# The MLP's first layer by a quadratic form and inside the second, split row loads, and the table's fill ahead of all other transfers

## The chip, the cores and the metric

The kernel runs on one core of one Trainium2 chip. The metric is the device time of one execution in microseconds, lower is better. It is one launch from inputs in HBM to the output in HBM.

## What is computed

A graph with N = 50000 nodes of C = 64 channels and E = 25000 edges, sorted by destination. Two residual blocks follow each other, each on relu(layernorm(x)). The change touches only the part of the second block that needs nothing of the nodes, a small MLP on the edges' three attributes:

```python
x = x + spline_block(relu(layernorm(x)), src, dst, edge_attr_2)   # two spline convolutions, K = 5, max over edges
h = relu(layernorm(x))
d = gelu(layer_norm(edge_attr_3 @ Wd1 + bd1, g1, b1))             # [E, 3] @ [3, 64]
d = gelu(layer_norm(d @ Wd2 + bd2, g2, b2))                       # [E, 64] @ [64, 64]
logits = (h @ W1)[dst] - (h @ W2)[src] + d
a = exp(logits - segment_max(logits, dst)[dst]); a = a / segment_sum(a, dst)[dst]
out = x + segment_sum(a * ((h @ W3)[src] + d), dst)
```

## The kernel before

Everything is float32. Edges are laid out as 196 tiles of 128 (TILES), in groups of four tiles: 49 groups (G), 49 groups of 1024 nodes beside them. The MLP runs over 25 sets (MG) of eight tiles (MT). Each engine has its own program; the order between them is made of semaphores, written by hand. The program goes through these stages:

- **Row loads.** SP loads src, dst and dst shifted by one either way into rows_i, 13 DMAs (lines 408 to 428). ACT loads the attributes ea3 and ea2, six DMAs (656 to 663). Each array comes as 128 whole rows, then FULL1 = 67 whole rows, then a rest of 40 edges; one of SP's has 127 rows. Then ACT loads 16 pieces of Wd1 (block diagonal, line 667), and Wd2, the scales and bd2 (671 to 675). All 19 row DMAs count into s_rows.
- **Preparation.** DVE, ACT's fill and POOL's weight loads wait for s_rows. DVE makes row numbers and run marks (1171 to 1186); PE turns 18 pieces (911) and DVE keeps them as columns (1191): srcI, dstI, outI, thirdI, vcol and E3x, which holds the three attributes and a 1 for each edge. SP writes the run marks begins_d and ends_d to HBM (432 to 436).
- **The fill.** ACT zeroes one third of the table T1, 50000 rows of 272 B, by one DMA from the tile zero (704), once the rows are there. POOL waits for it (s_zero) before its first scatter into T1, in conv 1.
- **MLP, first layer** (m1), 25 sets: ACT copies a set of E3x (714), PE turns it (923), ACT keeps it in nhT (720), PE multiplies it with Wd1 (929), DVE copies the product to DT (1265), ACT squares it (728), DVE sums (1218). Then one root and one reciprocal over all edges (733, 1226). ACT's hat weights of the splines (691 to 698) and DVE's set_up, with the centring of Wd2 and bd2, lie inside.
- **MLP, second layer** (m2), sets 0 to 18: DVE norms a set (1231), PE turns it in four pieces (939), ACT takes the gelu (742), PE multiplies with Wd2 in four pieces (952), DVE adds bd2 into DT (1281), ACT squares (747), DVE sums (1218). Sets 19 to 24 run between the convolutions, where conv 2 waits for the stores and scatters of conv 1.
- **conv 1, conv 2, the last gelu, attention**, which the change leaves as they are.

PSUM banks 0 and 1 take what is turned, 2 and 3 the products, each in turn. Queues: SP's DMAs are q1, ACT's q10, POOL's q0 in the profile. The lines that order the fill and the rows:

```python
            act.wait_ge(s_rows, ROW_LOADS)
            act.dma_start(T1z[0], zero[0:ZP, :].unsqueeze(1).broadcast_to([ZP, N // ZP, U])).then_inc(s_zero, 16)
...
            for g in (0, 1):
                gidx1(Group(None, g))
```

## Time and profile before

| | us |
|---|---|
| median of 3 runs | 1865.17 (1861.17 to 1870.98) |
| the profiled execution, its own time | 1864.15 |
| span of its trace | 1862.4 |
| busy PE / PE weight loads / DVE | 1541.3 / 997.8 / 1483.0 |
| busy ACT / POOL | 736.3 / 1260.4 |

The page cuts the span into 40 slices. In slices 2 and 3 the granted TensorE clock is 5 and 8 tenths, elsewhere mostly 8 or 9. Most of the span belongs to the convolutions and the attention; the stages above end at 141.5 us.
### The profile page before, as it was taken

To read this page: it belongs to the slowest core of one execution; us is meant where nothing else is said; L and a number is where in the kernel's file an instruction comes from. 1 tells how busy PE (TensorE), PEld (TensorE's weight loads), DVE (VectorE), ACT (ScalarE), POOL (GpSimd) and SP (SyncE) were. 2 spreads that over 40 slices of the span, in tenths; PEclk is the share of its full clock that TensorE was granted. 3 is DMA by queue.
4 is the path that set the end of the run, shared out by engine and by line. 5 is a ranking of instruction groups with operands and counts; after the bars stand their busy time and mean duration, and the time that the engine had idled before them with its cause. 6 is when DMAs were issued, how large, how long until landed. Compare 5 with 4: busy or idle time off the path is not lost.

```text
span 1862.4 us, 34017 instructions
## 1 busy us (share of the span) xinstructions
PE 1541.3 (83%) x7745; PEld 997.8 (54%) x7745; DVE 1483.0 (80%) x2831; ACT 736.3 (40%) x1841; POOL 1260.4 (68%) x1207
## 2 busy tenths in 40 slices
PE   2977888888888878999999999996776777677764
PEld 1264556665666546777777777774333333333332
DVE  3588999999999967999989989986766666666664
ACT  2463333333333323323323323235554455554443
POOL 4004777777777757777767767734577777777776
PEclk8588999999999988999999999998999899998897
DMA  5993544444444435888778777763233333323230
GB/s 97 146 123 65 105 104 100 104 104 104 105 99 105 103 64 163 236 238 230 225 221 227 232 228 228 222 175 79 62 78 65 66 66 66 66 70 65 64 69 18
DMA packets 408085, 232.10 MB, mean 125 GB/s; under 512 B 305989, under 2 KB 381958, under 8 KB 408046
## 3 DMA queue, kind: packets, MB, share of 16 engines
q1 hardware_dynamic: 311730, 151.97, 30.6%
q0 software_dynamic: 44864, 65.52, 16.4%
q10 hardware_dynamic: 51452, 14.18, 6.8%
q8 instruction: 14, 0.23, 0.1%
q14 instruction: 25, 0.20, 0.0%
HBM read 141.71 MB, written 92.64 MB: 126 GB/s over the span
## 4 chain that ended last, share of the span: by engine, by line
PE 30%; POOL 19%; issue 10%; DMA 2%; DVE 2%; ACT 1%; POOLq 0%; DVEq 0%; SPq 0%; ACTq 0%
PE bank L979 17%; POOL gath L581 10%; POOL out_dram L588 8%; PE bank L972 3%; PE bank L1021 2%; PE bank L1038 2%; PE bank L1010 1%; PE bank L999 1%; PE bank L1030 1%; PE bank L1047 1%; DMA gath<-M,gidx 1%; DMA arena<-T 1%; PE bank L939 1%; DVE arena L1231 0%; DMA T<-arena 0%
## 5 line engine op out<-in xcount | busy, mean ns | idle before, releaser
L979 PE MATMUL bank<-Wk,arena 128*128 128x320 f32 (+1 forms) x2352 | 655.1, 464 | 58.9 <-ACT arena L762 58.9
L979 PEld LDWEIGHTS bank<-Wk,arena 128*128 128x128 f32 (+1 forms) x2352 | 327.0, 189 | 304.8 <-issue 223.9
L581 POOL DMA_INDIRECT gath<-T,gidx x392 | 386.6, 986 | 147.3 <-issue 111.6
L581 POOL DMA_INDIRECT gath<-M,gidx x196 | 242.7, 1238 | 122.4 <-issue 58.2
L581 POOL DMA_INDIRECT gath<-in_x_dram,gidx x196 | 197.7, 1009 | 161.6 <-ACT gidx L679 102.8
L762 ACT ACTIVATE arena<-bank 128x256 f32<-128x256 f32 (+1 forms) x392 | 169.3, 432 | 308.7 <-PE bank L972 308.2
L588 POOL DMA_INDIRECT T<-srow,sidx x196 | 217.1, 1107 | 79.3 <-issue 66.7
L1347 DVE TENSOR_TENSOR arena<-bank,A 128x320 f32<-128x320 f32 x392 | 191.9, 490 | 64.4 <-PE bank L979 56.9
L588 POOL DMA_INDIRECT out_dram<-srow,sidx x196 | 200.8, 1025 | 61.1 <-issue 60.5
L972 PE MATMUL bank<-ident,arena 128*128 128x128 f32 x980 | 171.7, 274 | 10.7 <-DVE arena L1327 10.5
L972 PEld LDWEIGHTS bank<-ident,arena 128*128 128x128 f32 x980 | 124.4, 142 | 42.1 <-issue 7.5
L1339 DVE TENSOR_TENSOR_SCAN arena<-ends_cut,arena,bank 64x512 f32<-64x512 bf16 x98 | 123.9, 1264 | 0.3 <-PE bank L999 0.3
L1119 PE MATMUL bank<-lnq,means 128*128 128x512 f32 x98 | 56.2, 655 | 81.8 <-ACT lnq L891 81.8
L1100 PE MATMUL bank<-arena,Wqk 128*128 128x512 f32 x98 | 66.5, 766 | 52.7 <-DVE arena L1557 52.7
L1557 DVE SCALAR_TENSOR_TENSOR arena<-bank,arena 128x512 f32<-128x512 f32 x49 | 33.9, 692 | 87.8 <-ACT arena L898 87.8
L1021 PE MATMUL bank<-rootpair,nhT 128*128 128x128 f32 x784 | 103.5, 275 | 0.0
L1093 PE MATMUL bank<-DT,spread 128*128 (+1 forms) x392 | 102.3, 384 | 0.0
L1021 PEld LDWEIGHTS bank<-rootpair,nhT 128*128 128x128 f32 x784 | 95.4, 192 | 0.3
L875 ACT ACTIVATE arena<-bank 128x512 f32<-128x512 f32 x49 | 29.3, 597 | 163.5 <-PE bank L1110 163.5
L1327 DVE TENSOR_TENSOR arena<-lnc,a0r 128x320 f32<-128x320 f32 x196 | 93.8, 480 | 0.0
L779 ACT ACTIVATE arena<-bank 128x512 f32<-128x512 f32 x49 | 29.3, 597 | 154.5 <-PE bank L1030 154.5
L1093 PEld LDWEIGHTS bank<-DT,spread 128*128 128x128 f32 x392 | 72.8, 196 | 28.9 <-issue 23.4
(185 smaller groups left out, 2764.5 us busy)
## 6 DMA issues: line engine op xcount, KB each, us to landing
arena<-T SPq DMA_DIRECT2D x48, 816.0 KB
T<-arena SPq DMA_DIRECT2D x96, 272.0 KB
T<-zero ACTq DMA_DIRECT2D x1, 13281.2 KB, 114.8
B<-arena SPq DMA_DIRECT2D x49, 256.0 KB
arena<-B SPq DMA_DIRECT2D x49, 256.0 KB, 3.6
arena<-in_x_dram SPq DMA_DIRECT2D x48, 256.0 KB, 4.2
out_dram<-arena SPq DMA_DIRECT2D x48, 256.0 KB
begins_cut<-begins_d SPq DMA_DIRECT2D x49, 128.5 KB, 3.4
```

Of the source, the lines that this page charges most:

```text
L581: pool.indirect_dma_start(out=gath[slot][:, j, k, 0:width], out_offset=None, in_=table, in_offset=bass.IndirectOffsetOnAxis(gidx[slot][:, ...
L588: pool.indirect_dma_start(out=table, out_offset=bass.IndirectOffsetOnAxis(sidx[g.slot(SLOTS)][:, j:j + 1], 0), in_=srow[g.slot(SLOTS)][:, ...
L762: act.activation(ZT[j // 2][:, first:first + chunks, :], bank[j % 2][:, 0:chunks * P], ACT.Relu)\
L972: tr = pe.transpose(bank[j % 2][:, c * P:c * P + P], Z[g.parity][:, j // 2, (first + c) * P:(first + c + 1) * P], ident[:, :])
L979: return pe.matmul(bank[2 + r][:, 0:KO], ZT[q][rows, chunk, :], Wk[n - 1][rows, weights].rearrange("p k o -> p (k o)"), start=start, stop= ...
L1021: mm = pe.matmul(bank[7][:, q * P:q * P + P], nhT[:, q * P:q * P + P], root[n - 1][:, :], start=True, stop=True)
L1093: pe.matmul(bank[b + e.parity].rearrange("p (t h e) -> p h t e", h=2, e=P)[:, j], spread[:, j, :], pairs, start=(j == 0), stop=False, skip ...
L1100: pe.matmul(bank[b + g.parity][:, :], W[:, :, :].rearrange("p t c -> p (t c)"), XT[g.parity][:, :], start=False, stop=True, skip_group_che ...
L1119: pe.matmul(bank[7][:, :], means[:, :], squares, start=True, stop=True).then_inc(at["var"].sem, 1)
L1327: V_.tensor_tensor(Z[g.parity][:, j // 2, at_:at_ + KO].rearrange("p (k c) -> p k c", c=C), row.broadcast_to([P, K, C]), w.unsqueeze(2).br ...
L1339: V_.tensor_tensor_scan(agg[g.parity][:, ::-1], ends_cut[g.parity][:, ::-1], bank[4][0:C, ::-1], agg[1 - g.parity][:, 0:1], ALU.add, ALU.max)\
L1347: V_.tensor_tensor(V[:, j].rearrange("p (k o) -> p k o", o=C), bank[2 + j % 2][:, 0:KO].rearrange("p (k o) -> p k o", o=C), A1[:, bass.ds( ...
```

## The change

- **The fill first.** The memset of zero is DVE's first instruction, and ACT's first DMA is the fill of T1, ahead of its loads of the attributes.
- **Split row loads.** The 67 rows come as 64 and 3 (EVEN1 = 64), the 127 as 15 and 112; there are 26 row DMAs, 18 on SP and 8 on ACT. The Wd1 pieces move from ACT's queue to SP's, behind the rows.
- **Quadratic form.** With the weights centred, the variance of a first-layer row is a quadratic form of its three attributes and 1. ACT loads the four rows of Wd1 and bd1 into W4 on all partitions, right behind the fill; DVE waits for them before it waits for the rows, and makes the ten coefficients. It then turns the attribute columns first (ATTR_COLS = 10), evaluates the form over all 200 columns, keeps the other eight, and scales E3x by one over the root.
- **One stage for both layers.** PE turns E3x in 25 pieces and ACT keeps them in seven, in gath[2], gath[3] and e3last. The first-layer product then has the block of Wd1 as its weights and four pieces of E3x as its 512 columns, comes out turned already, and goes straight into the gelu. A set is now two tiles of each of four chunks. Copy, square, sum, norm and the four transposes of a set fall away.
- ACT's hat weights are split: the distances before the root, the rest in set 1 of layer 2. set_up runs before layer 2. POOL's gathers of conv 2 into gath[2] and gath[3] wait for 12 and 25 first-layer products.

```diff
+        def e3T(q):
+
+            if q == QUADS:
+                return e3last[:, :]
+            half = QUADS // 2
+            return gath[2 + q // half].rearrange("p t e c -> p (t e c)")[0:4 * MT, q % half * 4 * P:(q % half + 1) * 4 * P]
...
+        ATTR_COLS = len(turns)
...
+            def rows_of_rest(q, src, before=0):
+
+                at = P * P + before
+                sp.dma_start(rows_i[0:EVEN1, q, P:2 * P],
+                             src[at:at + EVEN1 * P].rearrange("(t p) -> t p", p=P)).then_inc(s_rows, 16)
+                sp.dma_start(rows_i[EVEN1:FULL1, q, P:2 * P],
+                             src[at + EVEN1 * P:at + FULL1 * P].rearrange("(t p) -> t p", p=P)).then_inc(s_rows, 16)
+                last = REST - max(before, 0)
+                sp.dma_start(rows_i[FULL1:FULL1 + 1, q, P:P + last],
+                             src[at + FULL1 * P:at + FULL1 * P + last].rearrange("(t p) -> t p", t=1)).then_inc(s_rows, 16)
...
+            sp.wait_ge(s_mem, 4)
+            src, dst = a["src"], a["dst"]
+            rows_of(0, 0, P, src)
+            rows_of(1, 0, P, dst)
+            rows_of(3, 0, P, dst, 1)
...
+            rows_of(2, 1, 16, dst, -1)
+            rows_of(2, 16, P, dst, -1)
+            rows_of_rest(0, src)
+            rows_of_rest(1, dst)
+            rows_of_rest(2, dst, -1)
+            rows_of_rest(3, dst, 1)
+            sp.wait_ge(s_mem, 7)
+            for j in range(MT):
+                sp.dma_start(Wd1[4 * j:4 * j + 3, j, :], a["L1_gnn_Wd1"]).then_inc(s_w1, 16)
...
+                    if n.h is None and n.off == 2:
+                        pool.wait_ge(m2["first"].sem, MG // 2)
+                    if n.h is None and n.off == 3:
+                        pool.wait_ge(m2["first"].sem, MG)
...
-            act.wait_ge(s_mem, 5)
+            ZP = 80
+            T1z = T1.rearrange("(p r three) u -> three p r u", p=ZP, three=3)
+            act.wait_ge(s_mem, 1)
+            act.dma_start(T1z[0], zero[0:ZP, :].unsqueeze(1).broadcast_to([ZP, N // ZP, U])).then_inc(s_zero, 16)
+
+            act.dma_start(W4[:, 0:3, :], a["L1_gnn_Wd1"].rearrange("(a k) c -> a k c", a=1).broadcast_to([P, 3, C]))\
+                .then_inc(s_w4, 16)
+            act.dma_start(W4[:, 3, :], a["L1_gnn_bd1"].rearrange("(a c) -> a c", a=1).broadcast_to([P, C]))\
+                .then_inc(s_w4, 16)
+            act.wait_ge(s_mem, 6)
             for buf, name in ((ea3, "edge_attr_3"), (ea2, "edge_attr_2")):
                 v = a[name]
+                for first, last in ((0, EVEN1), (EVEN1, FULL1)):
+                    at_ = P * P
...
+                for first, last in ((0, EVEN1), (EVEN1, FULL1)):
+                    at_ = P * P
+                    act.dma_start(buf[first:last, 1], v[at_ + first * P:at_ + last * P, :].rearrange("(t p) c -> t (p c)", p=P))\
+                        .then_inc(s_rows, 16)
                 act.dma_start(buf[:, 0], v[0:P * P, :].rearrange("(t p) c -> t (p c)", p=P)).then_inc(s_rows, 16)
...
+            act.wait_ge(s_col, ATTR_COLS)
+            hat_distances()
+            act.wait_ge(s_mvar, 1)
+            act.activation(mst[:, 2, :], mst[:, 1, :], ACT.Sqrt).then_inc(s_mroot, 1)
+            for q in range(QUADS + 1):
+                act.wait_ge(m1["turn"].sem, q + 1)
+                act.activation(e3T(q), bank[q][0:4 * MT, 0:e3T(q).shape[1]], ACT.Copy).then_inc(m1["turned"].sem, 1)
...
+                def gelu(n):
+                    wait(act, m2["first"], Group(None, n))
+                    wait(act, m2["product"], Group(None, n - 2))
+                    act.activation(mg[n % 2], bank[n % 2][:, :], ACT.Gelu, scale=mcol["g1"][:, :],
+                                   bias=mcol["b1"][:, :]).then_inc(m2["gelu"].sem, 1)
+
+                gelu(first)
+                for n in range(first, last):
+                    if n + 1 < last:
+                        gelu(n + 1)
+                    if n == 1:
+                        hat_weights()
+                    wait(act, m2["keep"], Group(None, n))
+                    wait(act, m2["var"], Group(None, n - 2))
+                    act.activation(mq[n % 2].rearrange("p (i t) c -> p i (t c)", t=2), pairs_of_set(DT, n), ACT.Square)\
+                        .then_inc(m2["square"].sem, 1)
+
+            act.wait_ge(s_mw, MLP_WEIGHTS)
             layer2(*LAYER2[0])
...
-            pe.wait_ge(s_wc, 3)
...
+            pe.wait_ge(s_e3, 2)
+            for c in range(MG):
+                tr = pe.transpose(bank[c // 4][0:4 * MT, c % 4 * P:c % 4 * P + P],
+                                  E3x[:, c * MT:c * MT + MT, :].rearrange("p t c -> p (t c)"), ident[:, :])
+                if c % 4 == 3 or c == MG - 1:
+                    tr.then_inc(m1["turn"].sem, 1)
...
+                def layer1(n):
+                    wait(pe, m1["turned"], Group(None, n // 4))
+                    wait(pe, m2["gelu"], Group(None, n - 2))
+                    weights = [Wd1[:, 2 * q:2 * q + 2, :].rearrange("k t c -> k (t c)") for q in range(4)]
+                    if n < MG - 1:
+                        mm = pe.matmul(bank[n % 2][:, :], weights[n % 4], e3T(n // 4), start=True, stop=True)
+                    else:
+                        for q in range(4):
+                            mm = pe.matmul(bank[n % 2][:, q * P:q * P + P], weights[q], e3T(QUADS), start=True, stop=True)
+                    mm.then_inc(m2["first"].sem, 1)
+
+                layer1(first)
+                for n in range(first, last):
+                    if n + 1 < last:
+                        layer1(n + 1)
+                    wait(pe, m2["gelu"], Group(None, n))
+                    wait(pe, m2["keep"], Group(None, n - 2))
+                    for q in range(MT // 2):
+                        mm = pe.matmul(bank[2 + n % 2][:, q * P:q * P + P], mg[n % 2][:, q * P:q * P + P],
+                                       Wd2[:, :, :].rearrange("k t c -> k (t c)"), start=True, stop=True)
+                    mm.then_inc(m2["product"].sem, 1)
+
...
+            own, cross = quad[:, 0:4], quad[:, 4:10]
+            dve.wait_ge(s_w4, 32)
+            centre_weights(0, W4, P, 4)
+            dve.wait_ge(s_wc, 3)
+            form(V_.tensor_tensor(squared, W4, W4, ALU.mult))
+            for i, at_ in ((0, 0), (1, 3), (2, 5)):
+                form(V_.tensor_tensor(crossed[:, at_:at_ + 3 - i, :], W4[:, i + 1:4, :],
+                                      W4[:, i:i + 1, :].broadcast_to([P, 3 - i, C]), ALU.mult))
+            dve.wait_ge(s_quad, q_)
+            form(V_.tensor_reduce(own, squared, AX, ALU.add))
...
+            keep_turned(0, ATTR_COLS)
+            dve.wait_ge(s_col, ATTR_COLS)
+            dve.wait_ge(s_quad, q_)
...
+            e3 = [E3x[:, :, c] for c in (0, 1, 2)]
+            done = [form(V_.tensor_scalar(forms[i], e3[i], coefficient(i, i), coefficient(i, 3), ALU.mult, ALU.add))
+                    for i in (0, 1, 2)]
+            for i, j in ((0, 1), (1, 2), (0, 2)):
+                dve.wait_ge(s_quad, done[i])
+                done[i] = form(V_.scalar_tensor_tensor(out=forms[i], in0=e3[j], scalar=coefficient(i, j), in1=forms[i],
+                                                       op0=ALU.mult, op1=ALU.add))
...
+            V_.tensor_scalar(mst[:, 1, :], forms[0], own[:, 3:4], EPS, ALU.add, ALU.max).then_inc(s_mvar, 1)
+            keep_turned(ATTR_COLS, COLS)
+            dve.wait_ge(s_mroot, 1)
+            V_.reciprocal(mst[:, 1, :], mst[:, 2, :]).then_inc(s_e3, 1)
+            dve.wait_ge(s_e3, 1)
+            V_.tensor_tensor(E3x[:, :, :], E3x[:, :, :], mst[:, 1, :].unsqueeze(2).broadcast_to([P, MG * MT, 4]), ALU.mult)\
...
+                def var(n):
+                    wait(dve, m2["square"], Group(None, n))
+                    v = mst[:, 0, :].rearrange("p (r t) -> p r t", t=2)
+                    V_.tensor_reduce(pairs_of_set(v, n), mq[n % 2].rearrange("p (i t) c -> p i t c", t=2), AX, ALU.add)\
+                        .then_inc(m2["var"].sem, 1)
+
+                for n in range(first, last):
+                    wait(dve, m2["product"], Group(None, n))
+                    V_.tensor_tensor(pairs_of_set(DT, n), bank[2 + n % 2].rearrange("p (i e) -> p i e", e=P),
+                                     bd2.rearrange("p t c -> p (t c)").unsqueeze(1).broadcast_to([P, 4, P]), ALU.add)\
+                        .then_inc(m2["keep"].sem, 1)
+                    if n > first:
+                        var(n - 1)
+                var(last - 1)
 
```

## Rows read from the trace of the kernel before

**Rows 1.** Stretches: window, us, busy (x) of PE/PEld/DVE/ACT/POOL, clock, DMA, GB/s

```profile
60.00:80.00 20.00, 20.00 (x27) 5.35 (x27) 10.81 (x17) 8.56 (x27) 0.00 (x0) 0.50 1.30 162
...
33.10:101.80 68.70, 56.70 (x75) 14.92 (x75) 38.53 (x75) 35.24 (x93) 15.07 (x22) 0.53 1.29 153
...
107.00:141.50 34.50, 27.62 (x211) 24.41 (x209) 32.62 (x54) 23.62 (x37) 0.00 (x0) 0.98 1.08 112
```

**Rows 2.** Order of time, DVE: start us, us, instruction, [idle before <-releaser]

```profile
25.20 0.29 DVE L1171 CAST arena<-arena 128x256 f32<-128x256 int32 x1 [19.41 <-DMA arena<-in_dst_dram]
...
32.40 0.70 DVE L1191 COPY E3x<-bank 128x68 f32<-128x68 f32 x3
...
99.43 0.26 DVE L1224 TENSOR_SCALAR mst<-mst 128x200 f32<-128x200 f32 x1
100.40 1.40 DVE L1226 RECIPROCAL mst<-mst 128x200 f32<-128x200 f32 x1 [0.70 <-ACT mst L733]
...
106.74 0.69 DVE L1281 TENSOR_TENSOR DT<-bank,bd2r 128x512 f32<-128x512 f32 x1 [2.26 <-PE bank L952]
...
141.51 0.41 DVE L1412 TENSOR_REDUCE jst<-gath 128x4 f32<-128x256 f32 x1
```

**Rows 3.** Order of time, ACT and the DMAs it issues (ACTq)

```profile
5.47 4.86 ACTq L662 DMA_DIRECT2D arena<-in_edge_attr_dram  x1
...
25.20 0.72 ACTq L704 DMA_DIRECT2D T<-zero  x1
...
35.58 4.22 ACT L691 ACTIVATE A<-vcol,knots 128x196 f32<-128x196 f32 x10
```

**Rows 4.** Order of time, the DMAs that SP issues

```profile
5.50 6.36 SPq L419 DMA_DIRECT2D arena<-in_dst_dram  x1
...
29.01 1.51 SPq L433 DMA_DIRECT2D begins_d<-arena  x1
```

**Rows 5.** DMA view, all queues, 10.4 to 16.4 us

```profile
DMA packets 200, 0.14 MB, mean 24 GB/s; under 512 B 41, under 2 KB 200, under 8 KB 200
```

**Rows 6.** The fill: its landing, GB/s of 26:28, q10 in 64:135 and 135:140.5

```profile
DMA to landing us min/median/max: 114.8/114.8/114.8
...
GB/s 0 0 0 0 0 0 0 0 0 0 0 33 114 169 201 180 207 223 207 180 207 201 190 185 207 196 201 185 212 190 190 190 196 185 169 169 147 174 174 169
...
q10 hardware_dynamic: 33905, 9.22, 126.1%
...
q10 hardware_dynamic: 895, 0.24, 30.4%
```

**Rows 7.** DMA view by queue: both of 26.5:35, then q1 of 35:41

```profile
q10 hardware_dynamic: 3957, 1.08, 92.1%
q0 software_dynamic: 80, 0.15, 14.6%
...
q1 hardware_dynamic: 381, 0.09, 9.8%
```

**Rows 8.** Order of time, PE

```profile
93.19 0.40 PE L923 MATMUL bank<-ident,e3s 128*32 128x128 f32 x1
93.51 3.78 PE L929 MATMUL bank<-Wd1blocks,nhT 32*128 32x512 f32 x4
...
104.63 2.08 PE L952 MATMUL bank<-Wd2blocks,arena 128*128 128x128 f32 x8
106.50 1.06 PE L939 MATMUL bank<-ident,arena 128*128 128x128 f32 x4
```

**Rows 9.** Order of time, POOL: the first scatter

```profile
175.02 1.03 POOL L588 DMA_INDIRECT T<-srow,sidx  x1 [6.30 <-issue]
```

**Rows 10.** Order of time, PE and DVE, between the convolutions

```profile
700.77 2.08 PE L952 MATMUL bank<-Wd2blocks,arena 128*128 128x128 f32 x8 [12.00 <-ACT arena L742]
...
714.41 0.69 DVE L1308 TENSOR_TENSOR lnc<-gath 128x512 f32<-128x512 f32 x1
...
721.46 0.69 DVE L1308 TENSOR_TENSOR lnq<-gath 128x512 f32<-128x512 f32 x1 [0.94 <-DMA gath<-T,gidx]
```

More of the change, by code:

```diff
@@ L226, in build @@
         ea3 = first.take([P, 2, P * 3])
+        W4 = first.take([P, 4, C])
+        squared = first.take([P, 4, C])
+        crossed = first.take([P, 6, C])
+        quad = first.take([P, 4 + 6])
+        forms = [first.take([P, MG * MT]) for _ in range(3)]
         vcol = sb("vcol", [P, 2, TILES])
@@ L349, in half_of @@
             return slice(g.parity * TPG, g.parity * TPG + TPG)
-        m1 = signals("mlp1", "copy turn turned product square keep var")
-        m2 = signals("mlp2", "norm turn gelu product keep square var")
+        m1 = signals("mlp1", "turn turned")
+        m2 = signals("mlp2", "first gelu product keep square var")
         m3 = signals("mlp3", "norm turn gelu")
@@ L912, in _ @@
             pe.wait_ge(s_col, COLS)
-            pe.wait_ge(s_wc, 3)
-            def step(g):
-                if (g + 1).within(MG):
-                    e = g + 1
-                    wait(pe, m1["copy"], e)
-                    wait(pe, m1["turned"], e - 2)
-                    pe.sem_inc(pe_gate, 1)
-                    pe.transpose(bank[e.parity][0:4 * MT, 0:P], e3s[e.parity][:, :], ident[:, :])\
-                        .then_inc(m1["turn"].sem, 1)
-                if g.within(MG):
-                    wait(pe, m1["turned"], g)
-                    wait(pe, m1["keep"], g - 2)
-                    pe.sem_inc(pe_gate, 1)
-                    pe.matmul(bank[2 + g.parity][:, :], e3T[g.parity], Wd1[:, :, :].rearrange("k t c -> k (t c)"),
-                              start=True, stop=True).then_inc(m1["product"].sem, 1)
-            each(pe, step, 1, 0, MG)
+            pe.wait_ge(s_e3, 2)
[4 more added lines that the diff above has]
+                    tr.then_inc(m1["turn"].sem, 1)
             def turn_chunk(g, s, mx):
@@ L944, in layer2 @@
             def layer2(first, last):
-                def step(g):
-                    if (g + 1).within(last, first):
-                        turn_chunk(g + 1, m2, mx)
-                    if g.within(last, first):
-                        wait(pe, m2["gelu"], g)
-                        wait(pe, m2["keep"], g - 2)
-                        for q in range(MT // 2):
-                            mm = pe.matmul(bank[2 + g.parity][:, q * P:q * P + P], mg[g.parity][:, q * P:q * P + P],
-                                           Wd2[:, :, :].rearrange("k t c -> k (t c)"), start=True, stop=True)
-                        mm.then_inc(m2["product"].sem, 1)
-                each(pe, step, 1, 0, last, first=first)
+                def layer1(n):
[18 more added lines that the diff above has]
+                    mm.then_inc(m2["product"].sem, 1)
+            end_of(pe, m1["turned"], QUADS + 1)
             pe.wait_ge(s_wc, 9)
@@ L1207, in _, with keep_turned, coefficient @@
-            centre_weights(0, Wd1, 4 * MT, MT)
+            def keep_turned(first, last):
+                for k in range(first, last):
+                    dest = turns[k][1]
+                    dve.wait_ge(s_tr, k + 1)
+                    V_.tensor_copy(dest, bank[k % 8][:, 0:dest.shape[1]]).then_inc(s_col, 1)
+            keep_turned(0, ATTR_COLS)
+            dve.wait_ge(s_col, ATTR_COLS)
+            dve.wait_ge(s_quad, q_)
+            def coefficient(i, j):
+                return own[:, i:i + 1] if i == j else quad[:, 4 + (0, 3, 5)[i] + j - i - 1:4 + (0, 3, 5)[i] + j - i]
```

196 lines of the change are left out of this document (70 added, 126 removed).

## The prediction

> **What bounds the kernel now.** I first cut the head of the span into stages with the table of stretches [rows 1]: row loads to 25.2 us, preparation to 33.1, the MLP's first layer to 101.8, 19 sets of the second layer to 141.5, then conv 1. DVE's order of time gives the joints [rows 2]: the first step on rows at 25.20, the last attribute column kept at 33.1, the first kept product of layer 2 at 106.74, the first sum of conv 1 at 141.51. Everything behind 141.5 is the same code but for the six sets between the convolutions, so the change is worth what it moves these two joints.
>
> In the first layer PE is the bound: 25 products of 32 rows by 512 columns, some 2.3 us a set with the transpose between them, at a granted clock of 0.50 to 0.53 (1.2 GHz) although PE is busy for 56.7 of 68.7 us [rows 1, 8]. In layer 2 the clock is 0.98 and DVE is the bound (32.6 of 34.5 us): three operations of 0.6 us spacing a set.
>
> The third thing to see is the fill of T1: 50000 pieces of 272 B on ACT's queue (q10), 114.8 us from issue to landing [rows 6], so until 140. The first scatter that waits for it starts at 175.02 [rows 9]. Nobody waits for the fill now, so an earlier end earns nothing by itself; it only makes room if conv 1 comes much earlier.
>
> **The change, part by part.**
>
> *Fill first.* It now goes out at about 1.2 us, after one small memset, since DVE's first memset comes at 0.8. Behind it on the same queue stand the two W4 loads, the eight loads of edge attributes and the twelve small MLP loads; DVE waits for W4 and then for all 26 row loads before its first step, and POOL waits for the rows too. Before, all ACT loads were ahead of the fill. What does a load cost that is issued behind a long queue? The rows: ACT's sixth load, a single row, was held for 4.86 us at issue while two transfers of 67 partitions stood ahead of it on q10, and SP's ninth, behind one of 127 partitions, for 6.36 us [rows 3, 4]. And of the sixteen Wd1 loads issued from 10.4 to 15.1, each with its completion writes, only 41 packets under 512 B, all queues together, moved in 10.4 to 16.4 [rows 5] where at least 64 were due: I read it that the parts that shared an engine with the long transfers waited for them. The fill, 80 partitions of 625 pieces, is 3125 pieces for each of 16 engines, so there is no free engine to slip through. I take it that the loads land behind the whole fill. Bound from below: they pass it and land as SP's loads do (rival C). Bound from above: the 114.8 us as it stands.
>
> The Trainium skill says the same in "DMA: Bandwidth & Descriptors", "Queues, rings and completion order": SP and ACT each own one ring per DMA engine, a ring's descriptors are consumed in order, and an engine takes turns only between rings. It is the rule that speaks against this change; by it rival C is excluded, while the trace alone, with its indirect rows, leaves C a chance.
>
> When does the fill end? Alone it moved 33905 packets in 71 us, 477.5 a us: 50000 take 104.7 us, plus a tail (895 in 5.0 us instead of 1.9, so 3.1) and 1.35 us to the first piece (eleven empty fortieths of 26 to 28 us after the issue at 25.20) [rows 3, 6]: 109.2. From 1.2 us that is 110.4; SP's row loads and Wd1 beside it (some 1300 packets at the same rate, estimated) put it at 112. The ends are 108 and 116. The attribute loads then take eight issues of 0.3 to 0.5 us and some 2.5 us to land: rows complete at **116** instead of 25.2.
>
> *Split row loads.* The 67- and 127-partition transfers held the issuing queues [rows 3, 4] and set the 25.2. In 64+3 and 15+112 pieces they no longer do. Behind the fill this is worth nothing: SP's loads are done long before 116. With the fill beside them SP's DMAs take up to 1.5 us to issue, as at 29.01 [rows 4], 18 of them 26 us and landing: about 30.
>
> *The quadratic form* on DVE: centring W4, squares, crosses and sums are 13 operations of 0.1 to 0.5 us, 4 us, from W4's landing near 113.5: the preparation starts at 117.5. From there: preparation and columns took 7.9 us, 25.20 to 33.1 [rows 2]. The change parts them: preparation 3.4 and the ten attribute columns 3.0, then twelve operations of 128x200, at 0.26 [rows 2] for one operand and an estimated 0.35 for two, 4.2 with their waits, then eight other columns 1.7, ACT's root behind ten hat distances of 4.22 us [rows 3], reciprocal 1.40 [rows 2], the scaling of 800 elements 1.05: 132.3. Then 25 transposes on PE at 0.32 (93.19 to 93.51, the step from transpose to product at the low clock [rows 8]) 8.2, and the last copy 0.3: the first product of layer 1 starts at **141.0**. set_up on DVE and the later centrings lie beside this.
>
> *Layer 1 fused into layer 2.* Removed: per set a PSUM copy, a square, a reduction, the normalising multiply and four transposes; that is DVE's two 0.6 slots in layer 1 and one of three in layer 2. But the 512-column product of 32 rows stays, and now runs in the same stretch as the four 128-column products. So PE is next to bind. At the low clock: 1.89 (four records in 3.78, two a product) plus 1.87 (104.63 to 106.50) [rows 8], 3.8 a set. At the full clock half of the first and 0.93 of the second: 1.9. DVE's two operations (1.2) and ACT's gelu and square (1.2) fit under either. ACT's hat weights (3.2) hide under a 3.8 set; at 1.9 they show for some 1.5.
>
> Which clock? The row with 32-row products, busy without a gap from 60 to 80, stays at 0.50 [rows 1]; it rose only in layer 2, all full-row work, after the set at 104.63 [rows 1, 8]. The new stretch is half the one and half the other, begins after an idle PE, and has a gap until the first gelu. I take the low clock, since no stretch of the trace has those products at the full one once they are all that PE does, and nothing here is free of them.
>
> Sum at the low clock: 141.0 + 19 x 3.8 = 213.2, plus keep, square and reduction of the last set 2.1: conv 1 starts at 215.4 instead of 141.5: **+74**. The clock of conv 1 itself starts low in both.
>
> *The six sets between the convolutions.* Before, the first product came at 700.77, ended by the wait for the gathers' indices, and conv 2 began at 714.41 [rows 10]. Now six products and four first-layer ones: 6 x 1.87 + 4 x 1.89 = 18.8, so 719.5, plus 2.1: 721.6 against 714.41. The next group was waiting for its gather until 721.46, idle for 0.94 [rows 10], so **+6** shows. At the full clock it is about 0. The two new waits in POOL's queue (12 and 25 first products) are ahead of the gathers of groups 2 and 3, which stand behind 16 and 24 gathers of 1.25 us, so they are met; behind them in POOL are only those gathers. e3T in gath is free again then.
>
> Profiled execution: span 1862.4, time 1864.2, the median of three is 1865.2. 1864.2 + 74 + 6 = **1944**.
>
> **The rivals.**
> A, the forecast: 1944.
> B, queued, but the mixed stretch gets the full clock: 141.0 less 2 for transposes, 19 x 1.9 = 36, 1.5 for the hats, 2 for the rise, 2.1 for the end: 180.5, +39; the six sets 0: **1903**. The stretch of 107 to 141.5 (0.98) speaks for it, the first layer's (0.53) against. The Trainium skill's "TensorE: Matmul & The Clock Gate", "What's actually happening", has idleness alone as the reason for the low clock: default throttled, released by a busy PE. By that rule this is the result; 60 to 80, busy and at 0.50, contradicts it.
> C, the other side: the attribute and W4 loads pass the fill or interleave with it as SP's do. It decides where the rows land: below about 36 us (116 less 80) the kernel is faster even at the low clock. Rows at about 30, so 86 us less: 1944 - 86 = **1858** at the low clock, 1903 - 86 = **1817** at the full one; conv 1 then starts at 94 or later, its first scatter 33.5 us later, so that the fill's end at 112 is covered. For it: SP's queue did move beside the fill (381 packets in 35 to 41) [rows 7]; against it: that is another queue, and even that moved nothing from 26.5 to 35, though SP had issued at 29.01 and before [rows 4, 7].
>
> **How the numbers follow.** A 0.55, B 0.32, C at the full clock 0.05, C at the low clock 0.05 (-0.3%, counted as the same), and 0.03 for what I don't see. The range: fill's end -4 to +4, DVE's chain and the set time (3.7 to 4.1) put A at 1932 to 1960; B has the same on a smaller sum, 1890 to 1915. **1890 to 1962** leaves out C and the tails. A difference of 0.5%, some 9 us, is about what a measurement of this kernel can tell from none: faster 0.07, same 0.05, slower 0.88.
>
> **What would show it.** Right: DVE's first cast near 117 with the landing of edge attributes as its releaser; ACT's issue of W4 or of an attribute load held for about 100 us; packets of q10 other than 272 B only at the end; PEclk at 5 through layer 2; conv 1 at about 215; later stages unchanged. Wrong: the first cast at 20 to 35 (then C, and the clock says which), or PE's second-layer sets at 1.9 us (then B).

## The result, and the profile after

| | us |
|---|---|
| before, median of 10 runs | 1865.32 (1860.5 to 1871.42) |
| after, median of 9 runs | 1939.68 (1935.85 to 1950.94) |
| ratio | 1.040, 95% interval 1.0376 to 1.0424 |
| the profiled execution of after, its own time / span | 1944.49 / 1942.7 |

The change costs 4%. The span grew by 80.3 us. Conv 1 starts 69.4 us later, and the rest of the 80.3 lies behind it. ACT's order of time shows where the 69.4 begins (lines of the kernel after; these rows answer to [rows 3]):

```profile
0.99 0.76 ACTq L700 DMA_DIRECT2D T<-zero  x1
1.78 103.37 ACTq L702 DMA_DIRECT2D arena<-in_L_gnn_Wd_dram  x1
105.19 0.44 ACTq L704 DMA_DIRECT2D arena<-in_L_gnn_bd_dram  x1
105.67 1.27 ACTq L711 DMA_DIRECT2D arena<-in_edge_attr_dram  x2
...
109.11 0.30 ACTq L714 DMA_DIRECT2D arena<-in_edge_attr_dram  x1
```

The fill (L700) goes out at 0.99. The next DMA on ACT's queue, the first of W4's two loads (three of its four rows), holds ACT for 103.37 us; the attribute loads (L711) follow only then. POOL and DVE show who waits for them. POOL's wait for the rows, before and after:

```profile
25.85 3.59 POOL L562 DMA_DIRECT2D Wk<-in_L_gnn_W_dram  x5 [24.10 <-DMA arena<-in_dst_dram]
...
112.03 3.59 POOL L599 DMA_DIRECT2D Wk<-in_L_gnn_W_dram  x5 [110.28 <-DMA arena<-in_edge_attr_dram]
```

DVE's order of time after, to be read against [rows 2]:

```profile
109.67 0.42 DVE L1204 TENSOR_REDUCE wsum<-arena 128x4 f32<-128x256 f32 x1 [103.92 <-DMA arena<-in_L_gnn_bd_dram]
...
113.13 0.29 DVE L1238 CAST arena<-arena 128x256 f32<-128x256 int32 x1
...
126.91 0.99 DVE L1290 TENSOR_TENSOR E3x<-E3x,mst 128x800 f32<-128x800 f32 x1
...
139.18 0.69 DVE L1355 TENSOR_TENSOR DT<-bank,bd2r 128x512 f32<-128x512 f32 x1 [5.83 <-PE bank L983]
...
210.92 0.41 DVE L1486 TENSOR_REDUCE jst<-gath 128x4 f32<-128x256 f32 x1
```

All rows and attributes are there near 112 instead of 25.2. DVE's first cast, the same operation as at 25.20 [rows 2], runs at 113.13; the rows were there by then, and it follows the quadratic form's coefficients, which kept DVE busy from 109.67 on. Queue by queue, the DMA view of 20 to 100 us has this:

```profile
q10 hardware_dynamic: 39491, 10.74, 130.2%
q1 hardware_dynamic: 330, 0.11, 1.5%
```

10.74 MB in 39491 packets is 272 B each: on ACT's queue there was the fill and nothing else. PE's order of time and the stretches (columns as in [rows 1]) show the fused stage:

```profile
128.05 4.85 PE L948 MATMUL bank<-ident,E3x 128*32 128x128 f32 x25 [7.42 <-DVE E3x L1290]
133.67 1.99 PE L970 MATMUL bank<-gath,Wd1blocks 32*128 32x512 f32 x4 [0.77 <-ACT e3last L758]
137.00 2.07 PE L983 MATMUL bank<-Wd2blocks,arena 128*128 128x128 f32 x8 [1.34 <-ACT arena L769]
139.00 2.07 PE L970 MATMUL bank<-gath,Wd1blocks 32*128 32x512 f32 x2
141.00 2.08 PE L983 MATMUL bank<-Wd2blocks,arena 128*128 128x128 f32 x8
```

```profile
60.00:80.00 20.00, 0.00 (x0) 0.00 (x0) 0.00 (x0) 0.00 (x0) 0.00 (x0) 1.00 1.32 138
...
140.00:200.00 60.00, 60.00 (x151) 34.18 (x150) 18.76 (x30) 23.90 (x34) 3.49 (x4) 0.50 0.03 3
```

From 60 to 80, the middle of the first layer in the kernel before, no compute engine works, only the DMA engines do. From 140 to 200 PE is busy without a gap at a granted clock of 0.50: one first-layer product and four second-layer ones every 4.00 us (137.00 to 141.00). The two first-layer products of 133.67, before that, took 1.0 us each; from 139.00 on one takes 2.0.

### The profile page after: what moved, and what is told of

Its sections match the earlier page's. It is cut to its first block, busy times and chain, and to the rows that moved or that the text cites. A ratio compares the mean times of both kernels' runs of the same rounds, so it can differ in the third digit from the quotient of the medians.

```text
span 1942.7 us, 33310 instructions
## 1 busy us (share of the span) xinstructions
PE 1548.6 (80%) x7651; PEld 1009.5 (52%) x7651; DVE 1445.6 (74%) x2780; ACT 717.3 (37%) x1773; POOL 1258.3 (65%) x1207
## 4 chain that ended last, share of the span: by engine, by line
PE 31%; POOL 16%; issue 9%; DMA 2%; DVE 2%; ACT 2%; POOLq 0%; DVEq 0%; SPq 0%; ACTq 0%
PE bank L1009 16%; POOL gath L618 8%; POOL out_dram L625 8%; PE bank L1002 3%; PE bank L1068 2%; PE bank L1051 2%; PE bank L1040 1%; PE bank L1060 1%; PE bank L1029 1%; PE bank L1077 1%; DMA gath<-M,gidx 1%; DMA arena<-T 1%; PE bank L983 1%; PE bank L958 1%; PE bank L1130 1%
## 5 line engine op out<-in xcount | busy, mean ns | idle before, releaser
L618 POOL DMA_INDIRECT gath<-T,gidx x392 | 386.3, 986 | 155.8 <-issue 113.1
L625 POOL DMA_INDIRECT T<-srow,sidx x196 | 215.2, 1098 | 84.1 <-issue 63.7
L1002 PE MATMUL bank<-ident,arena 128*128 128x128 f32 x980 | 172.1, 275 | 13.9 <-DVE arena L1401 13.7
L943 PE MATMUL bank<-ident,arena 128*128 128x128 f32 x18 | 4.1, 419 | 116.6 <-DVE arena L1253 116.6
L907 ACT ACTIVATE arena<-bank 128x512 f32<-128x512 f32 x49 | 29.3, 597 | 163.8 <-PE bank L1140 163.8
## 6 DMA issues: line engine op xcount, KB each, us to landing
T<-zero ACTq DMA_DIRECT2D x1, 13281.2 KB, 108.1
```

The costliest lines, as they stand in the source:

```text
L618: pool.indirect_dma_start(out=gath[slot][:, j, k, 0:width], out_offset=None, in_=table, in_offset=bass.IndirectOffsetOnAxis(gidx[slot][:, ...
L625: pool.indirect_dma_start(out=table, out_offset=bass.IndirectOffsetOnAxis(sidx[g.slot(SLOTS)][:, j:j + 1], 0), in_=srow[g.slot(SLOTS)][:, ...
L1002: tr = pe.transpose(bank[j % 2][:, c * P:c * P + P], Z[g.parity][:, j // 2, (first + c) * P:(first + c + 1) * P], ident[:, :])
```

## The experiments

The runs of the kernel before beside each batch had medians of 1861.3 to 1863.5, so ratios are given with each. "Conv 1 starts" is DVE's first sum of conv 1, as at 141.51 in [rows 2].

### The fill back behind the rows

```diff
-            act.dma_start(T1z[0], zero[0:ZP, :].unsqueeze(1).broadcast_to([ZP, N // ZP, U])).then_inc(s_zero, 16)
             act.dma_start(W4[:, 0:3, :], a["L1_gnn_Wd1"].rearrange("(a k) c -> a k c", a=1).broadcast_to([P, 3, C]))\
...
+            act.wait_ge(s_rows, ROW_LOADS)
+            act.dma_start(T1z[0], zero[0:ZP, :].unsqueeze(1).broadcast_to([ZP, N // ZP, U])).then_inc(s_zero, 16)
             act.wait_ge(s_col, ATTR_COLS)
```

> The kernel after, with one edit: the table's fill goes back behind the wait for the rows, as in the kernel before; all the rest of the change stays. My theory (the whole loss is the place of the fill): the rows and the attributes are complete at about 13 us instead of 112, the first product of layer 1 comes near 34 us, the 19 sets keep the 4.00 us each that they have in the kernel after (at a granted clock of 0.50), conv 1 starts near 111 us (before: 141.51) and the six sets between the convolutions still cost about 7 us more than before: 1841 us in all, faster than both kernels. Rival (the place of the fill doesn't matter, the loss sits in the new first layer and its low clock): within 10 us of the kernel after, 1930 to 1950. In between, if the fill now slows the weights or the node features beside layer 1: 1850 to 1880.

Measured: 1839.6 us, ratio 0.9873 (0.9831 to 0.9915). POOL's wait for the rows, PE and conv 1, each in order of time:

```profile
12.19 3.60 POOL L599 DMA_DIRECT2D Wk<-in_L_gnn_W_dram  x5 [10.44 <-DMA arena<-in_dst_dram]
...
32.38 1.98 PE L971 MATMUL bank<-gath,Wd1blocks 32*128 32x512 f32 x4 [0.72 <-ACT e3last L759]
...
109.63 0.41 DVE L1487 TENSOR_REDUCE jst<-gath 128x4 f32<-128x256 f32 x1
```

Two lines, the fill and a wait ahead of it, take 100 us off the kernel after. The rows come at 12.2, and conv 1 starts 101.3 us earlier. The rest of the change is a gain of 1.3%.

### The fill first in the kernel before

```diff
+            act.wait_ge(s_mem, 1)
+            act.dma_start(T1z[0], zero[0:ZP, :].unsqueeze(1).broadcast_to([ZP, N // ZP, U])).then_inc(s_zero, 16)
             for buf, name in ((ea3, "edge_attr_3"), (ea2, "edge_attr_2")):
...
-            act.wait_ge(s_rows, ROW_LOADS)
-            act.dma_start(T1z[0], zero[0:ZP, :].unsqueeze(1).broadcast_to([ZP, N // ZP, U])).then_inc(s_zero, 16)
```

Its zeroes are written first, too.

> The kernel before, with the one edit turned round: its zeroes are written first and the table's fill is the first transfer on ScalarE's queue, ahead of its attribute loads; layer 1, the row loads and the weights are those of the kernel before. My theory: ScalarE is held at its next issue until the fill is nearly out, so the attributes come at about 110 us instead of 25, and the whole of the start moves by some 86 us: 1951 us, as slow as the kernel after or slower. Rival (the loads pass the fill, or the loss is the new layer 1's): 1865 to 1880.

Measured: 1945.19 us, ratio 1.0441 (1.0395 to 1.0486). ACT's order of time: the load behind the fill is held again, here an attribute load, and conv 1 starts 84.1 us late.

```profile
3.53 95.62 ACTq L663 DMA_DIRECT2D arena<-in_edge_attr_dram  x1
```

```profile
225.57 0.41 DVE L1412 TENSOR_REDUCE jst<-gath 128x4 f32<-128x256 f32 x1
```

With the order alone the old kernel is as slow as the new one. The order costs 83 us here and 100 in the new kernel (1839.6 to 1939.68; 98 by the two ratios). There it also buries what the split loads give (13 us, below). And it uncovers half of the coefficients' 3.5 us (109.67 to 113.13), which DVE makes while it waits for the rows otherwise: DVE's first cast comes 0.65 us ahead of POOL's first load in the kernel with the fill back (11.54 against 12.19) and 1.10 us behind it in the kernel after (113.13 against 112.03). Together these make 98. The medians' other 2 us are not accounted for; the two fills were not alike either (101.2 us here from issue to landing, 108.1 in the kernel after).

### The other loads on SP's queue, the fill still first

```diff
             act.dma_start(T1z[0], zero[0:ZP, :].unsqueeze(1).broadcast_to([ZP, N // ZP, U])).then_inc(s_zero, 16)
-            act.dma_start(W4[:, 0:3, :], a["L1_gnn_Wd1"].rearrange("(a k) c -> a k c", a=1).broadcast_to([P, 3, C]))\
...
+            sp.dma_start(W4[:, 0:3, :], a["L1_gnn_Wd1"].rearrange("(a k) c -> a k c", a=1).broadcast_to([P, 3, C]))\
...
             rows_of(0, 0, P, src)
...
+            for buf, name in ((ea3, "edge_attr_3"), (ea2, "edge_attr_2")):
...
             for j in range(MT):
...
+            for q in (0, 1):
+                sp.dma_start(Wd2[C * q:C * q + C, q, :], a["L1_gnn_Wd2"]).then_inc(s_mw, 16)
```

> The kernel after, with the fill still the first transfer of all on ScalarE's queue, but every other early load that stood behind it there (the first layer's weights and bias, the attributes, the second layer's weights, scales and bias) issued on SyncE's queue among the rows. My theory (what costs is the queue behind the fill, not the fill's traffic): the rows and attributes are complete near 35 to 45 us, conv 1 starts near 135, 1864 us in all (1855 to 1880). Rival (the fill holds the DMA engines against any load, whichever queue it comes from): rows near 110, 1935 to 1950.

Measured: 1861.53 us, ratio 0.9996 (0.9978 to 1.0014); POOL's wait and conv 1:

```profile
37.63 3.59 POOL L622 DMA_DIRECT2D Wk<-in_L_gnn_W_dram  x5 [35.88 <-DMA arena<-in_edge_attr_dram]
```

```profile
135.28 0.41 DVE L1486 TENSOR_REDUCE jst<-gath 128x4 f32<-128x256 f32 x1
```

With the same fill at the same place the rows and attributes come at 37.6 from the other queue, against 112 from the fill's own. So of the 100 us some 75 are the queue and some 25 the shared DMA engines (12.2 against 37.6, which includes ten more issues on SP that the rows now wait for).

### Half of the fill first

```diff
-            act.dma_start(T1z[0], zero[0:ZP, :].unsqueeze(1).broadcast_to([ZP, N // ZP, U])).then_inc(s_zero, 16)
+            HALF = N // ZP // 2
+            act.dma_start(T1z[0, :, 0:HALF], zero[0:ZP, :].unsqueeze(1).broadcast_to([ZP, HALF, U])).then_inc(s_zero, 16)
...
+            act.wait_ge(s_rows, ROW_LOADS)
+            act.dma_start(T1z[0, :, HALF:], zero[0:ZP, :].unsqueeze(1).broadcast_to([ZP, N // ZP - HALF, U])).then_inc(s_zero, 16)
```

> The kernel after, with the fill cut in two halves of 6.6 MB: the first half is the first transfer of all, the second is issued behind the rows where the kernel before had the whole. My theory (ScalarE is held at its next issue until the queue ahead of it has nearly drained, so the hold goes with the bytes ahead): ScalarE is held some 50 us at its next issue instead of 103.37, the rows and attributes are complete near 57 to 60 us, conv 1 starts near 157, and the whole takes 1886 us (1875 to 1895). Rival (a fill that stands first costs its fixed price whatever its size, or the second half, which now runs beside layer 1, costs as much again): 1930 to 1950.

Measured: 1885.27 us (two runs), ratio 1.0121 (1.0090 to 1.0152).

```profile
1.43 48.11 ACTq L703 DMA_DIRECT2D arena<-in_L_gnn_Wd_dram  x1
```

Half the bytes ahead, 48.11 us of hold instead of 103.37, and 54 us off the time. The other half, beside layer 1, costs nothing to be seen.

### The split loads alone, and the new first layer alone

The kernel before with the split row loads (the 67 rows as 64 and 3, the 127 as 15 and 112):

```diff
+        EVEN1 = FULL1 - FULL1 % 16
+        ROW_LOADS = 16 * (6 * 4 + 2)
...
+                sp.dma_start(rows_i[0:EVEN1, q, P:2 * P],
...
+                sp.dma_start(rows_i[EVEN1:FULL1, q, P:2 * P],
```

> The kernel before with the split row loads alone (the third column of rows in one load of 112 rows and one of the rest, the shifted rows from row 1 to 16 and 16 on, the attributes of the second half in two); the fill keeps its place behind the rows. My theory: with 16 rows of a load to an engine the packets spread over all 16 engines, the rows are complete at about 13 us instead of 25.2, and all that follows moves up by 12: 1853 us. Rival (more issues on the same queue eat what the spreading gives): 1863 to 1868, no difference; at worst the eight more issues at some 1 us each: 1873.

Measured: 1848.81 us, ratio 0.9927 (0.9903 to 0.9952). POOL's wait for the rows ends at 12.1 instead of 25.9:

```profile
12.12 3.59 POOL L569 DMA_DIRECT2D Wk<-in_L_gnn_W_dram  x5 [10.37 <-DMA arena<-in_dst_dram]
```

The kernel after with the fill back and the loads unsplit:

```diff
-                sp.dma_start(rows_i[0:EVEN1, q, P:2 * P],
-                             src[at:at + EVEN1 * P].rearrange("(t p) -> t p", p=P)).then_inc(s_rows, 16)
-                sp.dma_start(rows_i[EVEN1:FULL1, q, P:2 * P],
-                             src[at + EVEN1 * P:at + FULL1 * P].rearrange("(t p) -> t p", p=P)).then_inc(s_rows, 16)
+                sp.dma_start(rows_i[0:FULL1, q, P:2 * P],
+                             src[at:at + FULL1 * P].rearrange("(t p) -> t p", p=P)).then_inc(s_rows, 16)
```

> The kernel after with the fill back behind the rows and the row and attribute loads unsplit as before (a load of 124 or 127 rows at once), so that the new first layer is alone. My theory (the three parts add up): the rows are complete at about 25 us as in the kernel before, 12 to 13 us later than with the split loads, and the time is that of the kernel with the fill back plus 13: 1852 us (1848 to 1857), 9 us less than the kernel before. Rival (the split loads paid only together with the old layer, or the new layer needs them): 1860 to 1866, no gain from the layer by itself.

Measured: 1851.41 us, ratio 0.9936 (0.9914 to 0.9959). The split kernels also issue SP's loads in another order, the long ones first. This kernel keeps that order without the split, and POOL has the rows at 26.67: the order gives nothing, the split does. The parts add up: -13.3 for the loads and -10.5 for the layer make -23.8, and both together gave -22.5. The new layer takes a whole stage away and gives so little; how much of that is its clock, the next runs show.

### The clock: first-layer products of 128 and of 64 rows

The kernel with the fill back, its 32-row operands padded with zeroes to 128 rows:

```diff
-        Wd1 = sb("Wd1blocks", [4 * MT, MT, C])
+        Wd1 = sb("Wd1blocks", [P, MT, C])
-        e3last = sb("e3last", [4 * MT, P])
+        e3last = sb("e3last", [P, P])
-            return gath[2 + q // half].rearrange("p t e c -> p (t e c)")[0:4 * MT, q % half * 4 * P:(q % half + 1) * 4 * P]
+            return gath[2 + q // half].rearrange("p t e c -> p (t e c)")[:, q % half * 4 * P:(q % half + 1) * 4 * P]
...
+            for t in (gath[2], gath[3]):
+                V_.memset(t.rearrange("p t e c -> p (t e c)"), 0.0)
+            V_.memset(e3last[:, :], 0.0).then_inc(s_pad, 1)
```

> The kernel with the fill back behind the rows, with layer 1's products padded with zeroes from 32 to 128 rows (weights and turned attributes; the results are the same), so that every product of the stage has 128 rows. Theory A (the half clock of this stage comes with the 32-row products, of which a set has one of 512 columns beside four of 128 rows and 128 columns): the granted clock in the stage rises from 0.50 to near 1, a set takes about 2.1 us instead of 4.00, conv 1 starts some 36 us earlier, at about 75, and the whole takes 1803 us (1798 to 1815). Theory B (the low clock has another cause, such as a queue of products without a gap or the state after the start): the clock stays at 0.50, a set at 4.00 us, the whole at 1840 (1836 to 1845). The memsets of the padding lie in VectorE's wait for the rows and cost under 1 us.

Measured: 1814.84 us, ratio 0.9741 (0.9718 to 0.9763). No kernel of the study is faster; the one with the fill earlier, further below, is level with it. The forecast was 1803, 12 us less; its range just holds the result. The same stretch, 52 to 70 us, with 32 rows:

```profile
52.00:70.00 18.00, 18.00 (x49) 10.87 (x50) 5.26 (x9) 6.24 (x9) 0.00 (x0) 0.50 1.32 147
```

with 128 rows, a short stretch ahead of it and then the same one, and one set of it in PE's order of time:

```profile
46.00:48.00 2.00, 2.00 (x6) 1.00 (x5) 1.16 (x2) 1.05 (x2) 0.00 (x0) 0.50 1.22 303
...
52.00:70.00 18.00, 18.00 (x104) 12.94 (x103) 13.08 (x21) 13.46 (x21) 0.00 (x0) 1.00 1.30 149
```

```profile
54.66 1.05 PE L987 MATMUL bank<-Wd2blocks,arena 128*128 128x128 f32 x8
55.55 1.02 PE L974 MATMUL bank<-gath,Wd1blocks 128*128 128x512 f32 x2
56.41 1.05 PE L987 MATMUL bank<-Wd2blocks,arena 128*128 128x128 f32 x8
```

The clock is 1.00 instead of 0.50, and a set takes 1.75 us instead of 4.00. Twice 1.75 is 3.50, so the clock accounts for all but 0.5 us of the 4.00; the traces don't say what that is. The padded kernel was at 0.50 as well from 46 to 48, after a gap of 2.09 us on PE, and came back from it; the kernel with 32 rows fell to 0.50 in its gap from 34.4 to 35.7 and stayed there until conv 1. The padding costs a product nothing (four records, two products, take 1.98 us at 33.19, as 1.98 with 32 rows at 32.38, both at a granted clock of 1.00), and later the clock is twice as high for all products, the second layer's too. Conv 1 starts at 75.03 instead of 109.63, and what follows conv 1, the six sets among it, is 8.5 us shorter. That makes 43.1 between the two traces, whose spans differ by 20.6 only (the medians by 24.8): conv 1 takes 22.5 longer. POOL's order of time, the fill's issue and its row in the page's list of DMA issues say where the rest went:

```profile
130.76 1.03 POOL L626 DMA_INDIRECT T<-srow,sidx  x1 [24.55 <-issue]
```

```profile
15.10 0.72 ACTq L753 DMA_DIRECT2D T<-zero  x1
...
T<-zero ACTq DMA_DIRECT2D x1, 13281.2 KB, 114.3
```

The fill, issued at 15.10, lands at 129.4, and the first scatter starts at 130.76 after 24.55 us of waiting, 55.7 us after conv 1's start instead of 33.5 [rows 2, 9]. The trace names no releaser for it. That it is the fill is read from the two times and from the program, in which POOL waits for the fill there. The fill itself took longer: 114.3 us, against 101.4 in the kernel with 32 rows, where it was issued at the same 15.10 but ended 7 us into conv 1 and not 54. Whether conv 1's own gathers slowed it was not tested.

With 64 rows instead (`Wd1` and `e3last` of 64 partitions):

> The kernel with the fill back behind the rows, with layer 1's products padded with zeroes to 64 rows instead of 128. If the clock of the stage goes with how many rows of the array the products use, something between 0.50 (32 rows, set of 4.00 us, 1840 us in all) and 1.00 (128 rows, set of 1.76 us, 1815 us): with a clock of 0.5 still 1840, with full clock 1815. My estimate is that 64 rows stay at 0.50 in the stage: 1838 us, because the product of 512 columns takes half of the stage's time at half the array. Rival: any padding will do (it was the form of the 32-row operands, not their size): 1815.

Measured: 1837.43 us (two runs), ratio 0.9874 (0.9852 to 0.9897).

```profile
52.00:70.00 18.00, 18.00 (x48) 10.71 (x48) 5.67 (x9) 5.84 (x9) 0.00 (x0) 0.50 1.31 148
```

64 rows stay at the low clock, as 32 do. PE is busy without a gap in all three rows of 52 to 70, so being busy doesn't decide it. No kernel between 64 and 128 rows was run, so it stays open whether the number of rows decides or that the operands fill all 128.

### The fill earlier, with its cover gone

With 128 rows, the fill right behind ACT's attribute loads, and the 12 loads of the second layer's weights, scales and biases on SP's queue behind Wd1's:

```diff
+            act.dma_start(T1z[0], zero[0:ZP, :].unsqueeze(1).broadcast_to([ZP, N // ZP, U])).then_inc(s_zero, 16)
-            for q in (0, 1):
-                act.dma_start(Wd2[C * q:C * q + C, q, :], a["L1_gnn_Wd2"]).then_inc(s_mw, 16)
...
-            act.wait_ge(s_rows, ROW_LOADS)
-            act.dma_start(T1z[0], zero[0:ZP, :].unsqueeze(1).broadcast_to([ZP, N // ZP, U])).then_inc(s_zero, 16)
```

> The kernel with the 128-row products, with the fill issued right behind ScalarE's attribute loads at 7.4 us instead of behind all its loads and the rows at 15.1; the 12 loads of the second layer's weights, scales and biases, which would stand behind it on ScalarE's queue, go to SyncE's queue behind Wd1's. My theory (with layer 1 at full clock the first scatter waits for the fill's end: 130.76 us, where 33.5 us after conv 1's start of 75.0 would be 108.5): the fill ends 7.7 us earlier, the rows and weights get up to 15 us later beside it without showing, the first scatter comes at 123 us, the whole at 1807 us (1803 to 1812). Rival (the rows and weights beside the fill come so late that they cost more than the fill gives, as with the fill first): 1820 to 1835.

Measured: 1816.51 us, ratio 0.9757 (0.9734 to 0.9781): no gain, a miss by 9.5 us, between the ranges of both theories. DVE's and POOL's order of time:

```profile
50.13 0.29 DVE L1210 TENSOR_REDUCE wsum<-Wd2blocks 128x2 f32<-128x128 f32 x1 [11.86 <-DMA bd2r<-in_L_gnn_bd_dram]
```

```profile
132.68 1.03 POOL L634 DMA_INDIRECT T<-srow,sidx  x1 [6.30 <-issue]
```

The fill landed at 116.9, 12.5 us earlier than in the kernel above. But the rows (20.48 instead of 12.21 in POOL's order of time) and above all the second layer's loads, issued beside it (50.13, above), came so late that conv 1 starts at 93.46, and its first scatter at 132.68 no longer waits for the fill: its 6.30 us of idle time are the same as in [rows 9]. I had allowed conv 1 a start 15 us later; it was 18.4, and it then took 39.2 us to its first scatter instead of 33.5; its gathers ran beside the fill until 116.9, which I take for the reason. So the 22 us by which conv 1 could start later unseen were used up, and 2 us more.

### The kernel after with 128 rows

The same padding on the kernel after, the fill first on ACT's queue.

> The kernel after itself (the fill first on ScalarE's queue), with layer 1's products padded to 128 rows: the other cause of its loss left as it is. My theory (the held queue and the half clock are two separate costs that add up): against the kernel after, conv 1 starts 34.6 us earlier (210.9 to 176), the six sets between the convolutions give another 8 us, and nothing waits for the fill, which is long out by the first scatter (it landed at 109 us): 1898 us (1893 to 1906). Rival (the full clock was a matter of the early start in those kernels, not of the rows): 1940. Rival (they overlap, as the fill's end held the first scatter in the kernel with the fill back): 1915 to 1925.

Measured: 1888.61 us (two runs), ratio 1.0131 (1.0101 to 1.0160), 51 less than the kernel after. The full clock has nothing to do with an early start, as the stretch of 137 to 160 shows:

```profile
137.00:160.00 23.00, 23.00 (x132) 16.65 (x131) 16.92 (x27) 16.87 (x26) 0.00 (x0) 1.00 0.00 1
```

The two costs are separate. My figure missed by 9.4 us, and the fill itself was faster in the profiled run, which I can't explain:

```profile
1.78 91.99 ACTq L704 DMA_DIRECT2D arena<-in_L_gnn_Wd_dram  x1
```

A hold of 91.99 instead of 103.37 is 11.4 of the 46.2 us by which conv 1 starts earlier (164.75); the other 34.8 are what the padding gave above (34.6).

## Why the prediction was right

**The place of the fill.** The forecast was case A, 1944, and the median is 1939.68. The profiled run's 1944.49 is closer by luck: conv 1 started 4.5 us earlier than forecast, and 4.6 us that nobody forecast made up for it. The forecast's main step, that loads behind the fill on ACT's queue land behind the whole of it, is shown by four runs: holds of 103.37, 95.62 and 48.11 us for a whole, a whole and half a fill ahead, and rows at 37.6 when the same loads take the other queue. The last shows what rival C would have needed, another queue, and bears out the crossing that I put at rows by 36 us: that kernel has its rows at 37.6 and no difference from before (0.9996). By the rule of the Trainium skill, "DMA: Bandwidth & Descriptors", "Queues, rings and completion order", that a ring is consumed in order and an engine takes turns only between rings, C was excluded; the trace agrees, with rows at 112.0.

**The sizes up to the first product.** I had rows complete at 116, they were at 112.0: the fill took 108.1 us from issue to landing instead of some 111, and behind it the loads landed within 3 us. Two steps of that sum don't add up as written: 1300 packets at 477.5 a us are 2.7 us, so that 110.4 becomes 113.1 and not 112, and eight issues and a landing, some 5.7 us, behind 112 are 117.7 and not 116. Both slips moved the forecast towards the result. What I had not seen is that ACT's hold ends 4 us ahead of the fill (105.15 against 109.1), so that the issues ran beside its end. Nor did the fill move those 33905 packets quite alone: q1 had 1109 in the same 64 to 135. The coefficients took 3.5 us (4), and half of them ran before the rows were in, which I had much the same (113.5 to 117.5, rows at 116). DVE's cast had not the landing of the attributes as its releaser, as I had said; POOL's load had. The 25 transposes took 4.85 us, not 8.2: I priced them at the low clock, and after the idle start they ran at the full one (1.00 from 128 to 133). Together 133.67 instead of 141.0. The split loads took SP 20 us to issue beside the fill (26 forecast) and were, as said, worth nothing there; alone they are worth 13.3 us.

**Layer 1 and 2 fused.** I had 3.8 us a set, it was 4.00: 2.00 for the long product (I had 1.89) and 2.00 for the four short ones (1.87). Against 3.8 that is 3.8 us over 19 sets. From the first product to conv 1 it was 77.25 us for a forecast of 74.4. Conv 1 starts at 210.92, +69.4, for a forecast of +74: two mis-sized terms, 7.3 too much and 2.9 too little.

**The clock.** I gave A 0.55 and B 0.32 on one argument: no 32-row product at the full clock once they are all that PE does. The argument was right in what it saw but had no cause. The padded kernels show one: the rows of the first layer's operands, 0.50 with 32 and 64, 1.00 with 128. The Trainium skill's "TensorE: Matmul & The Clock Gate", "What's actually happening", has idleness as the cause of the low clock; here PE is busy 60.0 of 60.0 us at 0.50, so the measurement decides against it. Case B's world was built too: the kernel after with 128 rows took 1888.6, against 1903 forecast for B. 11 of the 14 us between are its faster fill, by the profiled run.

**The six sets between the convolutions.** The joints, to be read against [rows 10], with the first indices of conv 2 before and after ahead of them:

```profile
697.75 0.20 ACT L684 ACTIVATE gidx<-srcI 128x4 int32<-128x4 int32 x1 [9.88 <-DMA T<-srow,sidx]
...
771.72 0.20 ACT L732 ACTIVATE gidx<-srcI 128x4 int32<-128x4 int32 x1 [9.57 <-DMA T<-srow,sidx]
```

```profile
774.74 2.08 PE L983 MATMUL bank<-Wd2blocks,arena 128*128 128x128 f32 x8 [9.30 <-ACT arena L769]
776.74 2.07 PE L970 MATMUL bank<-gath,Wd1blocks 32*128 32x512 f32 x2
```

```profile
796.63 0.69 DVE L1382 TENSOR_TENSOR lnc<-gath 128x512 f32<-128x512 f32 x1
...
802.58 0.68 DVE L1382 TENSOR_TENSOR lnq<-gath 128x512 f32<-128x512 f32 x1
```

From the first indices of conv 2, at 697.75 before and 771.72 after, conv 2's second group starts at 23.71 before and 30.86 after: +7.15 for a forecast of +6.

**What I did not forecast** is 4.6 us within conv 1 of the profiled run. From its start to the first indices of conv 2 it took 556.2 us before, 553.9 to 556.6 in the eight kernels whose conv 1 ran beside the fill for 9 us at most, and 560.8 in the kernel after, whose fill had long landed. DVE waited once for a gather, and the granted clock was 0.57 right after it:

```profile
303.64 0.42 DVE L1486 TENSOR_REDUCE jst<-gath 128x4 f32<-128x256 f32 x1 [3.69 <-DMA gath<-in_x_dram,gidx]
```

```profile
306.00:314.00 8.00, 6.74 (x26) 4.04 (x24) 6.03 (x14) 2.86 (x7) 3.48 (x4) 0.57 0.31 59
```

The median of after is 4.8 below its profiled run, so I take it for chance; I did not test it, and the other runs have no trace. So 69.4 + 7.15 + 4.6 - 0.8 for the rest make the 80.3.

## What to carry to other kernels

A long transfer that nobody needs soon does not belong ahead of short loads on the same queue: the issuing engine is held for nearly as long as the transfer lasts (103.37 of 108.1 us), whatever stands behind it. Put it behind them, or them on another queue, and look what it does to them there (25 us here). Once an early stage gets faster, look at what had been hidden under it: the same fill, issued at 15 us both times, was free until conv 1 came 35 us earlier, and then its end held conv 1 for some 22 us. And a stage with PE busy throughout can still be at half its speed: look at the granted clock of the stage before counting products, and try short operands padded to full height: fill back and padding together are 2.6% faster than the kernel before, 6.3% faster than the one after (0.9741 over 1.040).

## What was not expected of the hardware

- Zero rows pay. 96 rows of zeroes in one product of five take a stage from a clock of 0.50 to 1.00, with the work of DVE, ACT and the queues in it unchanged; 32 rows of zeroes do nothing. The long product took 0.86 us (55.55 to 56.41) against 2.00.
- The price of an issue on the other queue, beside the fill: with the fill back SP issues its 18 row loads in 8.3 us (2.18 to 10.5), in the kernel after in 20.1 (2.18 to 22.25), 1.2 to 1.7 each behind the first until 19 us and 0.3 to 0.5 from then on, one of 0.9 aside, though the fill goes on. What ends the slow part, I don't know.
- The same fill of 50000 pieces of 272 B took 96.2, 101.2 and 108.1 us from issue to landing in kernels where it went first, with the same instruction for it; 101.2 and 108.1 (with the other loads on SP's queue) were measured on the same chip.
